# Normaliser products of a linear-attention block: full-array products interleaved with a projection, against 64x64 quarters in two groups

## The chip, the cores and the metric

The kernel runs on the 8 NeuronCores of one Trainium2 chip, one batch element per core, with no exchange between cores. The metric is the device time of the slowest core in microseconds (us). Before the change the median of 3 runs is 1656.85 us (1655.44 to 1913.05).

## What is computed

Each core takes x of one batch element (8192 tokens, 1024 features) through a linear-attention layer and a gated feed-forward layer, each with a layer norm ahead and a layer norm plus residual behind. All biases are inputs. Cut to what matters:

```
h   = layernorm(x)
q,k,v = h@Wq+bq, h@Wk+bk, h@Wv+bv             # 16 heads of 64
qp  = relu(q @ rw[head]) + EPS                # 64 features a head
kp  = relu(k @ rw[head]) + EPS
kv  = sum over tokens of kp^T v               # 64x64 a head
norm = qp . (sum over tokens of kp)           # one number per token and head
out = (qp @ kv) / (norm + EPS)
x   = x + layernorm(out @ Wo + bo)
h   = layernorm(x);  hp = h of the token before
xr, xk = mu_r*h + (1-mu_r)*hp, mu_k*h + (1-mu_k)*hp
r   = sigmoid(xr @ W_r^T);  ka = relu(xk @ W_k^T)^2
x   = x + layernorm(r * (ka @ W_v^T))
```

## The kernel before

The program has two parts. The first (to about 515 us) folds weights and runs over all tokens once to collect the key sums. The second walks the 8192 tokens in NT = 16 tiles of 512 tokens; i is the tile and c one of NCH = 8 chunks of 128 features (two heads each). Activations of a tile stand transposed, features on the partitions and 512 tokens along the free axis.

Each engine has its own program, written out by hand in the order in which it runs, and the engines meet at named semaphores (`wait_ge`, `then_inc`). Nothing is scheduled by a tool: an instruction at the head of an engine's queue holds back all behind it.

TensorE's order in a middle tile i is: four `o_b` (attention output of tile i, one for each 128 tokens), four `v_b` (feed-forward value product of tile i-1), eight `q_b` (query features of tile i+1), then eight `k_b` (feed-forward key product of tile i) with the eight normaliser products `n_b` of tile i+1 between them, then four `r_b` (gate of tile i). `o_b`, `v_b` and `r_b` go through the helper `big` (L316), 16 matmuls each; `q_b` is L440 and `k_b` L593, 8 matmuls a chunk. In the first and last tile the `k_b` are cut into token halves (L585).

The normaliser of chunk c is one matmul (L447, `n_chunk`). Its weights `ksbd[:, c, :]` are 128x128 and hold the key sums of the chunk's two heads, each spread over a 64x64 diagonal block; the two other 64x64 blocks are zeros. Its moving side is `qn[:, c, :]` (the relu of the query features, 128 x 512 tokens), and its result lands in one PSUM bank, the sum of a head repeated on that head's 64 partitions.

ScalarE (ACT in the profile) evicts the query chunks (`q_out`, L1211) and, in `n_out`, takes the logarithm of each normaliser bank with a bias `cB` (L1222) and then `exp(-log)` (L1225) into a reciprocal slot `rcp[:, c % 2, :]` in region RKA. All its functions but the sigmoid (L1344) stand in one table; the sigmoid needs a table load before and after (L1338, L1346). VectorE (DVE) evicts the key chunks (`kr_of`, relu, L999), squares them (`ks_of`, L1005), and multiplies `qn` by the reciprocal (`q_norm`, L880). `f_of` (L936) evicts the value product; `d_of`, `xk_of` and `xr_of` (L950, L967, L987) mix tokens; `out_of` (L958) ends a tile.

PSUM has eight banks. Banks 0 to 3, as two pairs, serve `o_b`, `v_b` and `r_b`; banks 4 to 6 go round between the `q_b`, `k_b` and `n_b` of a tile, so a `k_b` waits until the bank's last product is evicted. Region RKB (4 KB) holds `h2tok`, from which the transposing DMA of the feed-forward input reads.

Of the kernel before, what the change touches and what calls it, by code (L numbers as in the profile page):

```python
# [14 lines left out]
NCH = 8  # L15
# [27 lines left out]
def build_program(S, NT):  # L43
# [80 lines left out]
    with ExitStack() as ctx:  # L124
# [37 lines left out]
        cB = e(nc.sbuf_tensor("cB", [128, NCH], F32))  # L162
        lneps = e(nc.sbuf_tensor("lneps", [128, 1], F32))
# [61 lines left out]
        rcp = f32(RKA).rearrange("p (n t) -> p n t", n=2)  # L225
# [18 lines left out]
        def staging(n):  # L244

            if n < 8:
                return stg[:, n, :], sem["wst%d" % n], 16
            if n % 2 == 0:
                return boB[:, :], sem["wstB"], 16 * (n // 2 - 3)
            if n < 23:  # L250
                return stgC, sem["wstC"], 16 * (n // 2 - 3)
            return boB[:, :], sem["wstB"], 16 * 9

# [36 lines left out]
        def tensor(pe):  # L290
# [252 lines left out]
            def q_b(i, c):  # L543

                if c >= 3:
                    pe.wait_ge(sem["qr"], 8 * i + c - 2)
                elif i == 1:
                    if c < 2:
                        pe.wait_ge(sem["qr"], 7 + c)
                    else:  # L550
                        pe.wait_ge(sem["nl"], 7)
                elif c == 1:
                    pe.wait_ge(sem["kr"], 8 * (i - 1))
                else:
                    pe.wait_ge(sem["nl"], 8 * i - 1 + c // 2)
                q_chunk(i, c, 4 + c % 3)

            def k_b(i, c):
# [9 lines left out]
                if i + 1 < NT:  # L568
                    if c < 2:
                        pe.wait_ge(sem["qr"], 8 * (i + 1) + 6 + 2 * c)  # L570
                    else:
                        pe.wait_ge(sem["nl"], 8 * (i + 1) + c - 1)
                elif c >= 3:
                    pe.wait_ge(sem["kr"], 8 * i + c - 2)
                else:
                    pe.wait_ge(sem["nl"], 8 * (i + 1))
                    pe.wait_ge(sem["kr"], 8 * i)
                b = 4 + (2 * c + 2) % 3
                if halved(i):

                    sl = slice(256 * (c // 4), 256 * (c // 4) + 256)
                    for j in range(2):
                        e = 2 * (c % 4) + j
                        for kd in range(NCH):
                            ins = pe.matmul(  # L585
                                bank(b)[:, 256 * j:256 * j + 256],
                                WF[:, kd, e * 128:(e + 1) * 128],
                                xk[:, kd, sl],
                                start=(kd == 0), stop=(kd == NCH - 1))
                    ins.then_inc(sem["pkf"], 1)  # L590
                    return
                for kd in range(NCH):
                    ins = pe.matmul(bank(b), WF[:, kd, c * 128:(c + 1) * 128],  # L593
                                    xk[:, kd, :],
                                    start=(kd == 0), stop=(kd == NCH - 1))
# [25 lines left out]
            for i in range(NT):  # L621
# [13 lines left out]
                for c in range(NCH):  # L635
                    k_b(i, c)
                    if i + 1 < NT:
                        n_b(i + 1, c)
# [6 lines left out]
        def vector(v):  # L645
# [231 lines left out]
            def q_norm(i, c):  # L877
                v.wait_ge(sem["rcp"], 8 * i + c + 1)
                v.wait_ge(sem["pn"], 8 * i + c + 1)
                v.scalar_tensor_tensor(qn[:, c, :], qn[:, c, :], EPS,  # L880
                                       rcp[:, c % 2, :], OP.add, OP.mult
# [110 lines left out]
            def kr_of(i, c):  # L992
# [3 lines left out]
                p = bank(4 + (2 * c + 2) % 3)  # L996
# [10 lines left out]
            for i in range(NT):  # L1007
# [55 lines left out]
                if 0 < i < NT - 1:  # L1063
                    for c in range(NCH):
                        kr_of(i, c)
                        if c > 0:
                            ks_of(i, c - 1)
                            q_norm(i + 1, c - 1)
                    q_norm(i + 1, 7)
                    ks_of(i, 7)  # L1070
# [13 lines left out]
        def scalar(sc):  # L1084
# [129 lines left out]
            def n_out(i, c, b):  # L1214
                n = 8 * i + c
                sc.wait_ge(sem["pn"], n + 1)
                if n == 0:
                    sc.wait_ge(sem["cB"], 1)
                    sc.wait_ge(sem["lo"], 1)
                if n >= 2:  # L1220
                    sc.wait_ge(sem["qn"], n - 1)
                sc.activation(rcp[:, c % 2, :], bank(b), AF.Ln,  # L1222
                              bias=cB[:, c:c + 1]).then_inc(sem["nl"], 1)
                sc.wait_ge(sem["nl"], n + 1)
                sc.activation(rcp[:, c % 2, :], rcp[:, c % 2, :], AF.Exp,  # L1225
# [4 lines left out]
            for c in range(NCH):  # L1230
                n_out(0, c, 6 + c % 2)
# [50 lines left out]
            def kr_of(i, c):  # L1282
                sc.wait_ge(sem["pkf"], 8 * i + c + 1)
                if c == 0:
                    sc.wait_ge(sem["pvf"], 4 * i)
                sc.activation(kunit(i, c), bank(4 + (2 * c + 2) % 3
                                                ).rearrange(
# [14 lines left out]
            for i in range(NT):  # L1302
# [12 lines left out]
                if i == 0:  # L1315
                    for c in range(2, NCH):
                        q_out(1, c, 4 + c % 3)
                elif i + 1 < NT:
# [16 lines left out]
                if i + 1 < NT:  # L1335
                    for c in range(NCH):
                        n_out(i + 1, c, 4 + (2 * c + 3) % 3)
# [282 lines left out]
```

## Time and profile before

| what | value |
|---|---|
| median of 3 runs | 1656.85 us |
| the profiled execution's own time | 1655.15 us |
| its span on the slowest core | 1653.6 us |
| spans of the 8 cores | 1644.9 to 1653.6 us |
| mean granted clock of TensorE by core | 0.993 to 0.995 |
| TensorE busy | 1595.6 us, 96% of the span |
| VectorE busy | 1125.4 us, 68% |
| ScalarE busy | 864.3 us, 52% |
| GpSimd busy | 334.2 us, 20% |

In timelines a row gives the start, the length, the engine and line, the operation with what it writes and reads, and how many like it were merged. The shown length of a matmul (0.38 us for 512 columns) includes its modelled way through the array; the next one starts earlier, so the spacing of starts is what counts. The same holds for two instructions in a row on ScalarE or VectorE that do not depend on each other.

### The profile page before, as it was taken

The page shows a single profiled execution, that of the slowest core. Times are in us where ns is not written, and L with a number is a line of the kernel's source. Part 1 is how long each engine was busy: PE and PEld are TensorE (multiplying, and loading weights), DVE is VectorE, ACT ScalarE, POOL GpSimd, SP SyncE. Part 2 cuts the span into 40 slices and gives each one's busy share as a digit, 9 for nine tenths or more (in the row PEclk, how much of TensorE's full clock was granted, in tenths as well). Part 3 has the DMA queues.
Part 4 walks back from the last instruction along what each step waited for, and adds up shares of the span by engine and source line. Part 5 has one row for each costly group of instructions (what it writes and reads, how often), then busy time and mean ns, then how long its engine had stood idle before and what let it go on. Part 6 is the DMA issues. An engine that isn't in the chain of part 4 may idle for free.

```text
span 1653.6 us, 25599 instructions; the slowest of 8 cores (1644.9 to 1653.6 us)
## 1 busy us (share of the span) xinstructions
PE 1595.6 (96%) x7526; PEld 743.9 (45%) x7676; DVE 1125.4 (68%) x1770; ACT 864.3 (52%) x1503; POOL 334.2 (20%) x286
## 2 busy tenths in 40 slices
PE   4989999999999999999999999999999999999996
PEld 2434444444444544444444444444444444444452
DVE  5956776777556675867657685675867658685683
ACT  4512222221106575766657675675766657575664
POOL 1523333433452202020120202102020120202000
PEclk9999999999999999999999999999999999999998
DMA  9796557864848415242342424324242342424212
GB/s 250 207 146 156 105 109 178 120 167 129 106 78 167 70 27 134 52 127 55 112 134 42 126 45 134 102 59 134 52 128 62 105 134 45 126 41 128 83 46 102
DMA packets 123384, 178.68 MB, mean 108 GB/s; under 512 B 81008, under 2 KB 81008, under 8 KB 123248
## 3 DMA queue, kind: packets, MB, share of 16 engines
q1 hardware_dynamic: 101280, 134.52, 29.4%
q0 software_dynamic: 13712, 42.47, 16.7%
q10 hardware_dynamic: 8256, 0.03, 0.5%
q8 instruction: 66, 1.08, 0.3%
q14 instruction: 70, 0.57, 0.1%
HBM read 168.58 MB, written 33.59 MB: 122 GB/s over the span
## 4 chain that ended last, share of the span: by engine, by line
PE 88%; DMA 3%; DVE 3%; issue 2%; ACT 2%; POOL 1%; DVEq 0%; SPq 0%; ACTq 0%; POOLq 0%
PE PS L316 38%; PE PS L440 12%; PE PS L593 12%; PE PS L347 11%; PE PS L333 11%; DMA RT<-xt 2%; PE PS L447 2%; DMA RST<-wkT 1%; PE PS L585 1%; POOL RKA L1384 1%; DVE bst L679 1%; ACT junk L1252 1%; ACT junk L1238 0%; DVE RYF L724 0%; PE PS L510 0%
## 5 line engine op out<-in xcount | busy, mean ns | idle before, releaser
L333 PE MATMUL PS<-RW,RT 128*128 128x512 bf16 x999 | 239.6, 382 | 8.1 <-DMA RT<-xt 6.4
L316 PE MATMUL PS<-RST,RV 128*128 128x512 bf16 x1002 | 222.1, 379 | 2.7 <-DVE RV L987 1.6
L316 PE MATMUL PS<-RWC,RW 128*128 128x512 bf16 x1003 | 222.5, 379 | 2.0 <-DVE RYF L936 1.0
L905 DVE TENSOR_TENSOR RYF<-PS,boB 128x1024 f32<-128x1024 f32 x64 | 78.4, 1225 | 213.8 <-PE PS L316 200.4
L316 PE MATMUL PS<-RWO,RT 128*128 128x512 bf16 x989 | 219.2, 379 | 1.1
L440 PE MATMUL PS<-RT,RWQ 128*128 128x512 bf16 x941 | 209.8, 379 | 1.9 <-DVE RV L748 0.9
L593 PE MATMUL PS<-RV,RST 128*128 128x512 bf16 x878 | 209.9, 379 | 0.9
L1384 POOL TENSOR_TENSOR RKA<-RKA,RYF 128x512 f32<-128x512 f32 x128 | 148.3, 1159 | 260.0 <-DVE RYF L733 255.2
L1399 POOL TENSOR_TENSOR RT<-RT,rB 128x1024 bf16<-128x1024 bf16 x60 | 126.4, 2129 | 300.3 <-DVE RYF L958 281.9
L333 PEld LDWEIGHTS PS<-RW,RT 128*128 128x128 bf16 x1024 | 100.1, 98 | 127.2 <-issue 10.1
L724 DVE SCALAR_TENSOR_TENSOR RYF<-PS,rstd,RKB 128x512 bf16<-128x512 f32 x128 | 95.9, 749 | 88.6 <-PE PS L333 87.0
L316 PEld LDWEIGHTS PS<-RST,RV 128*128 128x128 bf16 x1024 | 100.1, 98 | 122.3 <-issue 2.0
L316 PEld LDWEIGHTS PS<-RWC,RW 128*128 128x128 bf16 x1024 | 100.1, 98 | 122.0 <-issue 1.4
L316 PEld LDWEIGHTS PS<-RWO,RT 128*128 128x128 bf16 x1008 | 98.6, 98 | 118.9
L1366 POOL DMA_DIRECT2D RT<-xt x62 | 34.8, 563 | 571.4 <-PE PS L440 536.6
L440 PEld LDWEIGHTS PS<-RT,RWQ 128*128 128x128 bf16 x960 | 93.7, 98 | 113.6 <-issue 1.0
L593 PEld LDWEIGHTS PS<-RV,RST 128*128 128x128 bf16 x896 | 87.7, 98 | 105.7
L1344 ACT ACTIVATE RW<-PS 128x1024 bf16<-128x1024 f32 x64 | 65.6, 1025 | 129.2 <-PE PS L316 119.5
L999 DVE TENSOR_SCALAR RW<-PS 128x512 bf16<-128x512 f32 x120 | 83.0, 692 | 69.1 <-PE PS L593 66.9
L1211 ACT ACTIVATE RT<-PS,bqF 128x512 bf16<-128x512 f32 x128 | 84.2, 681 | 81.8 <-PE PS L440 80.4
L347 PE MATMUL PS<-RYF,RV 128*128 128x512 bf16 x502 | 120.7, 381 | 1.8 <-ACT RV L1149 1.3
L1222 ACT ACTIVATE RKA<-PS,cB 128x512 f32<-128x512 f32 x128 | 87.9, 687 | 62.2 <-PE PS L447 60.1
(133 smaller groups left out, 2041.4 us busy)
## 6 DMA issues: line engine op xcount, KB each, us to landing
RX<-x SPq DMA_DIRECT2D x128, 512.0 KB, 8.8
out<-RYF SPq DMA_DIRECT2D x64, 512.0 KB, 7.3
RT<-xt POOLq DMA_DIRECT2D x62, 512.0 KB, 9.1
RST<-wkT SPq DMA_DIRECT2D x8, 512.0 KB, 16.0
rB<-rsd SPq DMA_DIRECT2D x16, 256.0 KB, 4.2
boB<-wo SPq DMA_DIRECT2D x5, 512.0 KB, 5.0
boB<-wqT SPq DMA_DIRECT2D x4, 512.0 KB, 7.3
RWO<-wqT SPq DMA_DIRECT2D x4, 512.0 KB, 13.0
```

Of the source, the lines that this page charges most:

```text
L316: ins = pe.matmul(p[:, half * 512:(half + 1) * 512], lhs(kd), rhs(kd, half), start=(kd == 0), stop=(kd == NCH - 1))
L333: ins = pe.matmul(p, XT[j % 3][:, kd, i * 128:(i + 1) * 128], WP[:, kd, sl], start=(kd == 0), stop=(kd == NCH - 1))
L347: ins = pe.matmul(p, H[s // 2 % 2][:, t, d * 128:(d + 1) * 128], KP[:, t, sl], start=(t == 0), stop=(t == GS - 1))
L440: ins = pe.matmul(bank(b), WQ[:, kd, c * 128:(c + 1) * 128], (h1T1 if i == 1 else h1T)[:, kd, :], start=(kd == 0), stop=(kd == NCH - 1))
L593: ins = pe.matmul(bank(b), WF[:, kd, c * 128:(c + 1) * 128], xk[:, kd, :], start=(kd == 0), stop=(kd == NCH - 1))
L724: v.scalar_tensor_tensor(KP[:, t, sl], bank(bank_no("K", k)), rstd[:, u:u + 1], bkB[:, sl], OP.mult, OP.add).then_inc(sem["kst"], 1)
L905: v.tensor_tensor(YF[:, s % 2, :], pair(s % 2), boB[:, :], OP.add).then_inc(sem["ye"], 1)
L999: v.tensor_scalar(kunit(i, c), p, 0.0, None, OP.max).then_inc(sem["kr"], 1)
L1211: sc.activation(qn[:, c, :], bank(b), AF.Relu, bias=bqF[:, c:c + 1]).then_inc(sem["qr"], 1)
L1222: sc.activation(rcp[:, c % 2, :], bank(b), AF.Ln, bias=cB[:, c:c + 1]).then_inc(sem["nl"], 1)
L1384: g.tensor_tensor(kac[:, sl], kac[:, sl], KP[:, k % 8, sl], OP.add).then_inc(sem["kacc"], 1)
L1399: g.tensor_tensor(buf[:, sl, :], buf[:, sl, :], rB[:, :].unsqueeze(1).broadcast_to([128, 2, TT]), OP.mult).then_inc(sem["h1s"], 1)
```

## The change

From the second tile on (i >= 1), the eight normaliser matmuls of a tile become sixteen of 64 rows by 64 columns, in two groups of eight. A group covers two pairs p of chunks (2p and 2p+1). In a pair the four matmuls stand in the four quarters of the array: rows y (which half of the partitions, thus which head of a chunk) and columns h (which half of the partitions of the result). Only the diagonal blocks of `ksbd` are read. Row half y writes to bank `n_bank(p, y)`, that is 6 and 7 for even p and 2 and 3 for odd p. The column half is chosen as `h ^ y`, so the two heads of a chunk lie in different banks and in different halves of the partitions. One semaphore count is given for a pair, not for a chunk.

ScalarE therefore takes two logarithms of 64 partitions for each chunk (`n_quad`), each from the half bank where it lies to the half of the slot where it belongs, and one `exp` over 128 partitions as before. The biases in the new arrangement are in `cX`, made once by four small copies (`n_bias`) in tile 0. The reciprocal slots are four: two in RKA, two in RKB.

The first group stands behind `k_b(i, 0)`, the second behind `k_b(i, 4)`; both have new waits. Group 0 waits for the query chunks up to 5, for all logarithms of the tile before and for the last `f_of` of the tile before. Group 1 waits until the eight half logarithms of group 0 are done. `k_b` now uses banks 4, 5, 0, 1, 4, 5, 4, 5 (in the last tile 4 to 7 in turn), and its waits follow. `r_b(i, 1)`, which writes banks 2 and 3, waits for all sixteen logarithms. On VectorE `q_norm` stands one chunk later behind the `kr_of`s in middle tiles.

The core of the diff:

```diff
-        rcp = f32(RKA).rearrange("p (n t) -> p n t", n=2)
+        rcp = [f32(R).rearrange("p (n t) -> p n t", n=2) for R in (RKA, RKB)]
...
+        def n_bank(p, y):
+            return bank((6, 2)[p % 2] + y)
+        def k_bank(i, c):
+            if i == NT - 1:
+                return bank(4 + c % 4)
+            return bank((4, 5, 0, 1, 4, 5, 4, 5)[c])
...
                 if i + 1 < NT:
                     if c < 2:
-                        pe.wait_ge(sem["qr"], 8 * (i + 1) + 6 + 2 * c)
+                        pe.wait_ge(sem["qr"], 8 * (i + 1) + 7 + c)
+                    elif c < 4:
...
+                            pe.wait_ge(sem["fe"], 4 * (i - 1) + 3)
                     else:
-                        pe.wait_ge(sem["nl"], 8 * (i + 1) + c - 1)
+                        pe.wait_ge(sem["kr"], 8 * i + (1, 2, 5, 6)[c - 4])
...
-            def n_b(i, c):
-
-                if c == 0:
-                    pe.wait_ge(sem["qr"], 8 * i + 7)
-                else:
-                    pe.wait_ge(sem["kr"], 8 * (i - 1) + c)
-                n_chunk(i, c, 4 + (2 * c + 3) % 3)
+            def n_b(i, g):
+                pe.wait_ge(sem["qr"], 8 * i + (6 if g == 0 else 8))
+                if g == 1:
+                    pe.wait_ge(sem["nl"], n_end(i - 1) + 8)
+                else:
+                    pe.wait_ge(sem["nl"], n_end(i - 1))
...
+                        pe.wait_ge(sem["fe"], 4 * (i - 1))
+                for p in (2 * g, 2 * g + 1):
+                    for y in range(2):
+                        rs = slice(64 * y, 64 * y + 64)
+                        for h in range(2):
+                            c = 2 * p + (h ^ y)
+                            ins = pe.matmul(
+                                n_bank(p, y)[64 * h:64 * h + 64, :],
+                                ksbd[rs, c, rs], qn[rs, c, :],
+                                start=True, stop=True)
+                    ins.then_inc(sem["pn"], 1)
...
+                if s == 1 and i + 1 < NT:
+                    pe.wait_ge(sem["nl"], n_end(i + 1))
...
+            def n_quad(i, c):
+                p = c // 2
+                sc.wait_ge(sem["pn"], p_end(i, p))
...
+                for y in range(2):
+                    h = (c % 2) ^ y
+                    hs = slice(64 * h, 64 * h + 64)
+                    sc.activation(rslot(i, c)[64 * y:64 * y + 64, :],
+                                  n_bank(p, y)[hs, :], AF.Ln,
+                                  bias=cX[hs, 2 * p + y:2 * p + y + 1]
+                                  ).then_inc(sem["nl"], 1)
+                sc.wait_ge(sem["nl"], n_end(i - 1) + 2 * c + 2)
+                sc.activation(rslot(i, c), rslot(i, c), AF.Exp,
+                              scale=-1.0).then_inc(sem["rcp"], 1)
```

On TensorE, the last middle tile reads before the change, from its query projection (RWQ) over the key chunks (RST) and the normalisers (RRW) to the gate product; the other middle tiles read the same:

```order
549 L440 MATMUL PS<-RT,RWQ 128x512 x64
550 L593 MATMUL PS<-RV,RST 128x512 x8
551 L447 MATMUL PS<-RT,RRW 128x512
552 L593 MATMUL PS<-RV,RST 128x512 x8
553 L447 MATMUL PS<-RT,RRW 128x512
554 L593 MATMUL PS<-RV,RST 128x512 x8
555 L447 MATMUL PS<-RT,RRW 128x512
556 L593 MATMUL PS<-RV,RST 128x512 x8
557 L447 MATMUL PS<-RT,RRW 128x512
```

After the change a middle tile reads there (the line numbers are those of the changed kernel; L622 is the old L593, L643 the new normaliser, L339 the old L316):

```order
417 L463 MATMUL PS<-RT,RWQ 128x512 x64
418 L622 MATMUL PS<-RV,RST 128x512 x8
419 L643 MATMUL PS<-RT,RRW 64x512 x8
420 L622 MATMUL PS<-RV,RST 128x512 x32
421 L643 MATMUL PS<-RT,RRW 64x512 x8
422 L622 MATMUL PS<-RV,RST 128x512 x24
423 L339 MATMUL PS<-RST,RV 128x512 x64
```

Eight single matmuls, one behind each key chunk, became two bursts of eight, behind the first key chunk and behind the fifth.

On VectorE the same place reads before the change, with L999 `kr_of`, L1005 `ks_of` and L880 `q_norm`:

```order
1099 L999 TENSOR_SCALAR RW<-PS 128x512 x2
1100 L1005 TENSOR_TENSOR RW<-RW 128x512
1101 L880 SCALAR_TENSOR_TENSOR RT<-RT,RKA 128x512
1102 L999 TENSOR_SCALAR RW<-PS 128x512
1103 L1005 TENSOR_TENSOR RW<-RW 128x512
1104 L880 SCALAR_TENSOR_TENSOR RT<-RT,RKA 128x512
```

and after it, with L1044, L1050 and L925 in their places:

```order
1099 L1044 TENSOR_SCALAR RW<-PS 128x512 x2
1100 L1050 TENSOR_TENSOR RW<-RW 128x512
1101 L1044 TENSOR_SCALAR RW<-PS 128x512
1102 L1050 TENSOR_TENSOR RW<-RW 128x512
1103 L925 SCALAR_TENSOR_TENSOR RT<-RT,RKA 128x512
1104 L1044 TENSOR_SCALAR RW<-PS 128x512
```

The first multiplication by a reciprocal moved behind one more eviction and one more square; the count of instructions is the same.

## Rows read from the trace of the kernel before

**Rows 1.** The page: busy shares of the span, and TensorE's clock in 40 slices.

```profile
PE 1595.6 (96%) x7526; PEld 743.9 (45%) x7676; DVE 1125.4 (68%) x1770; ACT 864.3 (52%) x1503; POOL 334.2 (20%) x286
...
PEclk9999999999999999999999999999999999999998
```

**Rows 2.** Waits of TensorE: total us, times, longest.

```profile
PE PS L316 <- DVE RV L987: 1.6, 1, 1.6
...
PE PS L447 <- ACT RKA L1222: 0.4, 1, 0.4
```

**Rows 3.** Timeline, TensorE in a middle tile: start, length, line, operation.

```profile
1002.76 13.98 PE L316 MATMUL PS<-RWO,RT 128*128 128x512 bf16 x63
...
1044.20 1.89 PE L593 MATMUL PS<-RV,RST 128*128 128x512 bf16 x8
...
1045.93 0.38 PE L447 MATMUL PS<-RT,RRW 128*128 128x512 bf16 x1
...
1059.74 13.98 PE L316 MATMUL PS<-RST,RV 128*128 128x512 bf16 x63
...
1073.55 11.82 PE L316 MATMUL PS<-RWO,RT 128*128 128x512 bf16 x53
```

**Rows 4.** Weight loads of the normaliser, and two one-column matmuls with their own weights.

```profile
L447 PEld LDWEIGHTS PS<-RT,RRW x128: 95/98/98, 499.0 to 1554.9; 128*128 128x128 bf16 x128
...
487.24 0.16 PE L386 MATMUL PS<-ones,RW 128*128 128x1 bf16 x1
...
487.26 0.16 PE L383 MATMUL PS<-ones,RW 128*128 128x1 bf16 x1
```

**Rows 5.** Timeline, ScalarE in the same middle tile.

```profile
1037.33 1.25 ACT L1211 ACTIVATE RT<-PS,bqF 128x512 bf16<-128x512 f32 x2
...
1045.91 0.20 ACT L1299 ACTIVATE ssf<-ssf 128x2 f32<-128x2 f32 x1
...
1046.46 0.69 ACT L1222 ACTIVATE RKA<-PS,cB 128x512 f32<-128x512 f32 x1 [0.35 <-PE PS L447]
1047.24 0.63 ACT L1225 ACTIVATE RKA<-RKA 128x512 f32<-128x512 f32 x1
...
1061.49 1.28 ACT L1338 ACT_TABLE_LOAD   x1
...
1063.51 1.02 ACT L1344 ACTIVATE RW<-PS 128x1024 bf16<-128x1024 f32 x1 [0.74 <-PE PS L316]
```

**Rows 6.** Timeline, tile 0's normalisers, where logarithm and exp follow without a gap.

```profile
512.11 0.68 ACT L1222 ACTIVATE RKA<-PS,cB 128x512 f32<-128x512 f32 x1
512.88 0.63 ACT L1225 ACTIVATE RKA<-RKA 128x512 f32<-128x512 f32 x1
513.42 0.67 ACT L1222 ACTIVATE RKA<-PS,cB 128x512 f32<-128x512 f32 x1
...
513.15 0.38 PE L447 MATMUL PS<-RT,RRW 128*128 128x512 bf16 x1 [0.42 <-ACT RKA L1222]
```

**Rows 7.** Timeline, VectorE: half-partition and full operations, last `f_of`, one key chunk.

```profile
497.30 0.68 DVE L868 TENSOR_TENSOR RKB<-RKA,PS 64x512 bf16<-64x512 f32 x1 [3.62 <-PE PS L361]
...
1030.80 1.23 DVE L936 SCALAR_TENSOR_TENSOR RYF<-PS,RW 128x1024 f32<-128x1024 f32 x1 [1.60 <-PE PS L316]
...
1050.09 0.69 DVE L999 TENSOR_SCALAR RW<-PS 128x512 bf16<-128x512 f32 x1 [0.32 <-PE PS L593]
...
1050.69 0.41 DVE L1005 TENSOR_TENSOR RW<-RW 128x512 bf16<-128x512 bf16 x1
1051.03 0.69 DVE L880 SCALAR_TENSOR_TENSOR RT<-RT,RKA 128x512 bf16<-128x512 bf16 x1
```

**Rows 8.** Timeline, end of the key chunks of tile 0.

```profile
560.52 0.69 DVE L999 TENSOR_SCALAR RW<-PS 128x512 bf16<-128x512 f32 x1
...
562.48 0.69 DVE L999 TENSOR_SCALAR RW<-PS 128x512 bf16<-128x512 f32 x1
...
564.19 13.97 PE L316 MATMUL PS<-RST,RV 128*128 128x512 bf16 x63 [1.60 <-DVE RV L987]
```

More of the change, by code:

```diff
@@ L252, in staging, with rslot, n_end, p_end @@
             return boB[:, :], sem["wstB"], 16 * 9
+        def rslot(i, c):
+            return rcp[c // 2 % 2 if i > 0 else 0][:, c % 2, :]
+        def n_end(i):
+            return 8 + 16 * i
+        def p_end(i, p):
+            return 8 + 4 * (i - 1) + p + 1
+        def n_bank(p, y):
[4 more added lines that the diff above has]
+            return bank((4, 5, 0, 1, 4, 5, 4, 5)[c])
         def halved(i):
@@ L592, in k_b @@
                 for kd in range(NCH):
-                    ins = pe.matmul(bank(b), WF[:, kd, c * 128:(c + 1) * 128],
+                    ins = pe.matmul(p, WF[:, kd, c * 128:(c + 1) * 128],
                                     xk[:, kd, :],
@@ L636, in tensor @@
                     k_b(i, c)
-                    if i + 1 < NT:
-                        n_b(i + 1, c)
+                    if i + 1 < NT and c in (0, 4):
+                        n_b(i + 1, c // 4)
                 for s in range(NSUB):
@@ L1067, in vector @@
                             ks_of(i, c - 1)
-                            q_norm(i + 1, c - 1)
+                        if c > 1:
+                            q_norm(i + 1, c - 2)
+                    ks_of(i, 7)
+                    q_norm(i + 1, 6)
                     q_norm(i + 1, 7)
-                    ks_of(i, 7)
                 else:
@@ L1212, in q_out, with n_out @@
                               bias=bqF[:, c:c + 1]).then_inc(sem["qr"], 1)
[L1214 to L1217, printed above, removed]
+            def n_out(c, b):
+                sc.wait_ge(sem["pn"], c + 1)
+                if c == 0:
                     sc.wait_ge(sem["cB"], 1)
                     sc.wait_ge(sem["lo"], 1)
-                if n >= 2:
-                    sc.wait_ge(sem["qn"], n - 1)
-                sc.activation(rcp[:, c % 2, :], bank(b), AF.Ln,
+                if c >= 2:
+                    sc.wait_ge(sem["qn"], c - 1)
+                sc.activation(rslot(0, c), bank(b), AF.Ln,
@@ L1223, in n_out, with n_bias @@
                               bias=cB[:, c:c + 1]).then_inc(sem["nl"], 1)
-                sc.wait_ge(sem["nl"], n + 1)
-                sc.activation(rcp[:, c % 2, :], rcp[:, c % 2, :], AF.Exp,
+                sc.wait_ge(sem["nl"], c + 1)
+                sc.activation(rslot(0, c), rslot(0, c), AF.Exp,
+                              scale=-1.0).then_inc(sem["rcp"], 1)
+            def n_bias():
+                for y in range(2):
+                    for h in range(2):
+                        k = h ^ y
+                        sc.activation(cX[64 * h:64 * h + 64, y:NCH:2],
+                                      cB[64 * y:64 * y + 64, k:NCH:2],
+                                      AF.Copy).then_inc(sem["cX"], 1)
@@ new lines, in n_quad @@
+            def n_quad(i, c):
+                p = c // 2
+                sc.wait_ge(sem["pn"], p_end(i, p))
+                if c == 0:
+                    sc.wait_ge(sem["dd"], 4 * i)
+                    if i == 1:
+                        sc.wait_ge(sem["cX"], 4)
+                if c >= 4:
+                    sc.wait_ge(sem["qn"], 8 * i + c - 3)
+                elif c == 0:
+                    sc.wait_ge(sem["qn"], 8 * i)
+                for y in range(2):
+                    h = (c % 2) ^ y
[6 more added lines that the diff above has]
+                sc.activation(rslot(i, c), rslot(i, c), AF.Exp,
@@ L1230, in scalar @@
             for c in range(NCH):
-                n_out(0, c, 6 + c % 2)
+                n_out(c, 6 + c % 2)
                 if c + 3 < NCH:
@@ L1317, in scalar @@
                         q_out(1, c, 4 + c % 3)
+                    n_bias()
                 elif i + 1 < NT:
```

32 lines of the change are left out of this document (19 added, 13 removed), and 2 rows, old and new, of the table SEMS.

## The prediction, made before the changed kernel ran

> **What bounds the kernel now.** I read the page first. TensorE is busy 96% of the span, the next engine 68%, and the granted clock stands near full (the 2.4 GHz level) in every slice [rows 1]. Then the waits of TensorE: in the 16 tiles it waits for another engine hardly at all; the largest entries there are single waits of 1.6 us and less, one of them at the seam of tile 0 [rows 2]. Then the timeline of a middle tile. From one attention output to the next is 1073.55 - 1002.76 = 70.79 us. In that time TensorE runs 5 x 64 + 8 = 328 matmuls of 512 columns, so one takes 70.79 / 328 = 0.216 us, start to start, with no gap in the tile [rows 3]. A middle tile is therefore worth its number of matmul slots times 0.216 us, plus whatever the change adds between them. ScalarE and VectorE have room, but they stand in series behind the normalisers, and they matter if TensorE comes to wait for them.
>
> **What the change removes on TensorE.** Eight slots go, 8 x 0.216 = 1.73 us a tile. In their place are four pairs with four quarter matmuls each. If the quarters of a pair run side by side, a pair takes one slot, so 4 x 0.216 = 0.86 us, and 0.86 us a tile is saved. No row shows a matmul on part of the array, so this stays bounded: side by side in all four quarters (0.86 us saved), two by two (8 slots, nothing saved), or one after another (16 slots, 1.73 us lost). I take the first: no two quarters are the same part of the array, and the two row halves write to different PSUM banks. Issue does not stand against it, since matmuls that each have weights of their own started 0.02 to 0.03 us apart [rows 4], and a group has only eight.
>
> The Trainium skill, "TensorE: Matmul & The Clock Gate", Part 3 (Packing small matmuls), says that quarters overlap and that a packed set spans one matmul plus some 4 ns for each further tile. By it a pair would cost 12 ns more than a slot, 0.05 us a tile. No run here shows it so far.
>
> **What the change adds on TensorE.** The array changes its layout four times a tile: into quarters and back, for each group. The trace has no such switch. The low bound is nothing. For the high bound, the array empties and the next weights are loaded in the open: a 512-column matmul is shown 0.38 us long where the next starts after 0.216, so 0.16 us of way out [rows 3], and a load is 0.098 us [rows 4], together 0.26 us. I take 0.16 us, the emptying alone, as loads run ahead elsewhere in this trace, and call it D.
>
> The Trainium skill, "TensorEngine Tiling (Array Packing)", Tiling Modes, speaks against the change here: a change of tiling mode drains TensorE. By that rule the four switches are not free, and the case below in which they cost nothing falls away; the price in the sum is from the rows.
>
> **ScalarE's chain, and the new wait of group 1.** This is the place where the change adds a wait that may bind. Positions are those of the tile in [rows 3, 5]. TensorE reaches group 0 at 1045.93. Before, the first logarithm started 0.53 us after its matmul (1046.46), with ScalarE free since about 1046.11 [rows 5]; now it is 1046.46 + D. A chunk then costs three operations. I price a half logarithm like a full one, since the free length is the same: on VectorE 64 x 512 took 0.68 us, 128 x 512 0.69 [rows 7]. Two independent ones are 1.25 - 0.69 = 0.56 us apart [rows 5]; the exp follows its logarithm by 0.77, and the next logarithm follows the exp by 0.54 [rows 6]. That is 1.87 us a chunk. The eighth half logarithm ends 3 x 1.87 + 0.56 + 0.69 = 6.86 us after the first begins, at 1053.32 + D. TensorE started 0.36 us after the logarithm that it waited for had ended (512.79 to 513.15) [rows 6], so group 1 can start at 1053.68 + D. Without the wait it would start at 1045.93 + D + 0.43 + D + 32 x 0.216 + D = 1053.27 + 3D. With D = 0.16 these are 1053.84 and 1053.75: a stall of 0.1 us. While TensorE waits, the array empties anyway, so wait and switch overlap: with D = 0 the stall is 0.41 us, with D = 0.26 none. Behind the waiting matmul stand `k_b(i, 5)` and all the rest of TensorE's program, so a stall is paid in full.
>
> **The other waits I cost at nothing.** Group 0 and `k_b(i, 2)` wait for `f_of`, whose last ended at 1032, 13 us early [rows 7]. Group 0's query chunks and the old logarithms are long done. After group 1, ScalarE starts its first logarithm at 1053.84 + 0.53 = 1054.37, the last ends at 1054.37 + 6.17 + 0.69 = 1061.2, and the last exp at about 1061.9. `r_b(i, 1)`, which now waits for the last logarithm, comes at 1054.4 + 24 x 0.216 + 16 x 0.216 = 1063.1, so there is 1.8 us of cover. The table load (1.28 us [rows 5]) then ends at 1063.2, the first sigmoid ends at about 1064.5, and `r_b(i, 2)` wants it at 1066.5. That is 2 us of cover. VectorE has 0.60 + 0.34 + 0.69 = 1.63 us a chunk [rows 7] against 1.73 of TensorE, and its last `q_norm` ends some 0.4 us later than now; `o_b` needs it 10 us later. The extra work of ScalarE, 15 tiles x 8 x 0.56 = 67 us, lies beside TensorE. `k_b` in new banks waits for evictions at least two chunks old.
>
> **Tile 0** (normalisers of tile 1) gains nothing. There VectorE sets the pace, one key chunk in 562.48 - 560.52 = 1.96 us with the gate's mixing between, and TensorE waits 1.60 us for it afterwards [rows 8]. What TensorE saves it waits longer. The four small copies lie in that slack. The last tile has no normalisers. That leaves 14 tiles.
>
> **The sum.** Saved 0.86; four switches 0.64; stall 0.1; net 0.12 us a tile, 1.7 us in 14 tiles. From the profiled execution's 1655.15 that gives 1653.5. The median shown (1656.85) stands 1.7 us above it, and the lowest run (1655.44) 0.3 above; I stay with the profiled execution.
>
> **Rivals.**
> - *Switches free, chance 0.2.* D = 0, with the stall of 0.41: 0.45 a tile, 6.3 us, 1649. If the wait doesn't bind either, 12 us, 1643. For it: weight loads run ahead of matmuls everywhere. Against: the layout is one for the array as a whole.
> - *Switches dear, 0.13.* D = 0.26: 4 x 0.26 - 0.86 = 0.18 lost, +2.5 us, 1657.7. For it: after a change of layout the load has nothing to hide behind.
> - *Quarters overlap only two by two, or the loads go in series, 0.12.* Two by two: nothing saved, 0.64 lost, 14 x 0.64 = 9 us, 1664. Sixteen loads of 0.098 in series would be 1.57 us a tile, 0.16 saved, +6.7 us, 1662. Two matmuls of a pair read the same 64 partitions at two places at once, and no row shows that this goes at full speed.
> - *Group 1 waits for the logarithms in earnest, 0.08.* This ends slower than before. It decides from the point at which the chain exceeds TensorE's 7.3 us by more than about 0.2. If two half logarithms are 0.77 apart, like dependent ones [rows 6], instead of 0.56, the eighth ends 4 x 0.21 = 0.84 later, the stall is 0.94, and the tile loses 0.64 + 0.94 - 0.86 = 0.72: +10 us, 1665. For it: cover is nil at this place. Against: the two halves touch different partitions and banks.
> - *Quarters one after another, 0.04.* 1.73 + 0.64 = 2.37 lost, +33 us, 1688. Then the change doesn't do what it says.
>
> The forecast itself has 0.43, its own range 1650 to 1657.
>
> **How the numbers follow.** About 2% is what a measurement of this kernel can tell from no change, that is 33 us. All cases but the last lie within it, and no case saves more than 12 us. So faster 0.01, same 0.94, slower 0.05 (the serial case, and a little for a stall larger than priced). The range goes from the free switches without stall (1643) to a little over the stall in earnest and the two by two (1668); it leaves out the serial case and the tails of others.
>
> **What the profile after would show.** Middle tiles 70.7 us long instead of 70.79. Quarter matmuls in fours with starts close together, and 0.43 us from the first of a group to the last plus 0.2. A gap of 0.16 us beyond the slot ahead of each group and behind it. Group 1 starting 7.75 us after group 0, within 0.4 us of the end of the eighth half logarithm. Half logarithms 0.69 us long and 0.56 apart. Tile 0 unchanged in length, with a wait at `r_b` of more than 1.6 us. The prediction is wrong in its main step if starts in a group are 0.1 us or 0.2 us apart, or if the tile is shorter by 0.4 us or longer by 0.2.

## The result and the profile after

The changed kernel takes 1667.37 us (median of 7 runs, lowest 1662.98); the kernel before 1656.85. The ratio of the two is 1.0051, with a 95% interval of 1.0039 to 1.0063: slower by half a percent, some 8 us, and clear of noise, though far within 2%. The profiled execution took 1667.44 us. Its slowest core (7) is 1665.9 us long and the others 1657.9 to 1661.1; core 7 began its tiles at 521.9 us, the others at 514.0 to 518.5, so it was late by some 6 us in a part that the change does not touch, and the cores' median, 1660 against 1652 us before, is the fairer reading of a single profile. In some executions, of either kernel, the cores of one die ran at a lower clock; ratios leave those out, and tiles below are read on cores at full clock.

TensorE in the page of after, then its waits (total us, times, longest), which answer to [rows 1, 2]:

```profile
PE 1601.0 (96%) x7796; PEld 735.0 (44%) x7796; DVE 1126.0 (68%) x1770; ACT 941.8 (57%) x1627; POOL 333.5 (20%) x286
```

```profile
PE PS L329 <- DVE RWC L703: 22.0, 8, 10.9
PE PS L643 <- ACT RKB L1298: 12.1, 15, 0.8
PE PS L356 <- DMA RT<-xt: 9.5, 3, 6.3
PE PS L339 <- DVE RV L1032: 2.1, 1, 2.1
```

The new entry is the second: 15 waits of the quarter products (L643) for a half logarithm (L1298), 0.8 us each, one in every tile that has normalisers. The share of busy time hides it (96% as before). TensorE's timeline in a middle tile of after, to lay beside [rows 3]:

```profile
1011.77 13.98 PE L339 MATMUL PS<-RWO,RT 128*128 128x512 bf16 x64
...
1053.21 1.89 PE L622 MATMUL PS<-RV,RST 128*128 128x512 bf16 x8
1055.03 0.63 PE L643 MATMUL PS<-RT,RRW 64*64 64x512 bf16 x8
1055.59 7.08 PE L622 MATMUL PS<-RV,RST 128*128 128x512 bf16 x32
1063.48 0.63 PE L643 MATMUL PS<-RT,RRW 64*64 64x512 bf16 x8 [0.81 <-ACT RKB L1298]
1064.03 5.35 PE L622 MATMUL PS<-RV,RST 128*128 128x512 bf16 x24
...
1083.04 13.98 PE L339 MATMUL PS<-RWO,RT 128*128 128x512 bf16 x64
```

The tile is 1083.04 - 1011.77 = 71.27 us long, 0.48 more than before. The eight matmuls of group 0 are shown in 0.63 us, so eight starts lie within 0.63 - 0.38 = 0.25 us: the quarters do run side by side. The key chunk before them ends its slots at 1053.21 + 8 x 0.216 = 1054.94, and the next begins at 1055.59, so the group with both switches costs 0.65 us, where four full-array slots cost 0.86. Up to group 1 the change gains. Then group 1 starts 8.45 us after group 0.

ScalarE in another middle tile, from the first half logarithm of group 0 on; the quarter products started at 1126.30:

```profile
1126.93 1.39 ACT L1298 ACTIVATE RKA<-PS,cX 64x512 f32<-64x512 f32 x2 [0.54 <-PE PS L643]
1128.41 0.63 ACT L1303 ACTIVATE RKA<-RKA 128x512 f32<-128x512 f32 x1
1129.07 1.39 ACT L1298 ACTIVATE RKA<-PS,cX 64x512 f32<-64x512 f32 x2
1130.55 0.63 ACT L1303 ACTIVATE RKA<-RKA 128x512 f32<-128x512 f32 x1
1131.09 1.37 ACT L1298 ACTIVATE RKB<-PS,cX 64x512 f32<-64x512 f32 x2
1132.55 0.63 ACT L1303 ACTIVATE RKB<-RKB 128x512 f32<-128x512 f32 x1
1133.21 1.39 ACT L1298 ACTIVATE RKB<-PS,cX 64x512 f32<-64x512 f32 x2
...
1134.74 0.63 PE L643 MATMUL PS<-RT,RRW 64*64 64x512 bf16 x8 [0.80 <-ACT RKB L1298]
```

ScalarE waits for no other engine between these. Two half logarithms take 1.39 us together, one after the other with no overlap (0.70 apart), where two full-width evictions took 1.25 [rows 5]. A chunk is 2.14, 2.02 and 2.12 us long, start to start. The eighth logarithm ends at 1134.60, 7.67 us after the first began, and TensorE goes on 0.14 us later.

### The profile page after: what moved, and what is told of

Same layout as the page of the kernel before. It is cut to its first block, busy times and chain, and to the rows that moved or that the text cites. A ratio compares the mean times of both kernels' runs of the same rounds, so it can differ in the third digit from the quotient of the medians.

```text
span 1665.9 us, 25931 instructions; the slowest of 8 cores (1657.9 to 1665.9 us)
## 1 busy us (share of the span) xinstructions
PE 1601.0 (96%) x7796; PEld 735.0 (44%) x7796; DVE 1126.0 (68%) x1770; ACT 941.8 (57%) x1627; POOL 333.5 (20%) x286
## 4 chain that ended last, share of the span: by engine, by line
PE 81%; ACT 7%; DMA 5%; issue 4%; DVE 2%; POOL 1%; DVEq 0%; ACTq 0%; SPq 0%; POOLq 0%
PE PS L339 38%; PE PS L463 13%; PE PS L356 11%; PE PS L370 11%; PE PS L622 6%; DMA RT<-xt 4%; ACT RKA L1298 3%; ACT RKB L1298 2%; DMA RST<-wkT 1%; PE PS L614 1%; PE PS L643 1%; POOL RKA L1462 1%; ACT junk L1330 1%; ACT junk L1316 0%; PE PS L533 0%
## 5 line engine op out<-in xcount | busy, mean ns | idle before, releaser
L356 PE MATMUL PS<-RW,RT 128*128 128x512 bf16 x1024 | 244.1, 384 | 9.6 <-DMA RT<-xt 9.5
L339 PE MATMUL PS<-RST,RV 128*128 128x512 bf16 x1024 | 223.6, 379 | 2.1 <-DVE RV L1032 2.1
L339 PE MATMUL PS<-RWC,RW 128*128 128x512 bf16 x1024 | 223.8, 379 | 0.7 <-DVE RYF L981 0.7
L339 PE MATMUL PS<-RWO,RT 128*128 128x512 bf16 x1008 | 220.2, 379 | 0.0
L622 PE MATMUL PS<-RV,RST 128*128 128x512 bf16 x896 | 200.5, 379 | 0.0
L339 PEld LDWEIGHTS PS<-RST,RV 128*128 128x128 bf16 x1024 | 100.1, 98 | 122.7 <-issue 2.3
L339 PEld LDWEIGHTS PS<-RWC,RW 128*128 128x128 bf16 x1024 | 100.1, 98 | 121.7 <-issue 1.1
L339 PEld LDWEIGHTS PS<-RWO,RT 128*128 128x128 bf16 x1008 | 98.6, 98 | 118.9
L1044 DVE TENSOR_SCALAR RW<-PS 128x512 bf16<-128x512 f32 x120 | 82.9, 691 | 88.1 <-PE PS L622 81.9
L622 PEld LDWEIGHTS PS<-RV,RST 128*128 128x128 bf16 x896 | 85.4, 98 | 110.6 <-issue 11.5
L370 PE MATMUL PS<-RYF,RWC 128*128 128x512 bf16 x512 | 120.8, 379 | 0.0
```

Of the source, the lines that this page charges most:

```text
L339: ins = pe.matmul(p[:, half * 512:(half + 1) * 512], lhs(kd), rhs(kd, half), start=(kd == 0), stop=(kd == NCH - 1))
L356: ins = pe.matmul(p, XT[j % 3][:, kd, i * 128:(i + 1) * 128], WP[:, kd, sl], start=(kd == 0), stop=(kd == NCH - 1))
L370: ins = pe.matmul(p, H[s // 2 % 2][:, t, d * 128:(d + 1) * 128], KP[:, t, sl], start=(t == 0), stop=(t == GS - 1))
L622: ins = pe.matmul(p, WF[:, kd, c * 128:(c + 1) * 128], xk[:, kd, :], start=(kd == 0), stop=(kd == NCH - 1))
L1044: v.tensor_scalar(kunit(i, c), p, 0.0, None, OP.max).then_inc(sem["kr"], 1)
```

## The experiments

The theory after this reading (A): the quarter products gain 0.42 us a tile, and the wait at group 1 costs 0.9, because ScalarE's half logarithms lose the overlap that full ones have. The rival (B): the quarters and the switches cost the time, and the wait is only where it is booked. All short diffs are against the changed kernel unless said otherwise. Tiles are measured between the same operations of two neighbouring middle tiles.

**One logarithm a chunk.**

```diff
-                for y in range(2):
-                    h = (c % 2) ^ y
...
+                sc.activation(rslot(i, c), n_bank(p, c % 2), AF.Ln,
+                              bias=cX[:, c:c + 1]
+                              ).then_inc(sem["nl"], 2)
```

> Takes away half of ScalarE's added work and leaves all of TensorE's change: each chunk has one logarithm over 128 partitions of one of its pair's two banks instead of two half logarithms from both (the reciprocals then mix heads of a pair; the rest is computed as before). Theory A (the new stall ahead of group 1 is ScalarE's chain, and the quarter products themselves gain): a chunk costs ScalarE 0.77 + 0.54 = 1.31 us, the fourth logarithm pair is done long before TensorE comes, no wait on ScalarE at group 1, middle tile 70.79 - 0.42 = 70.37 us, time against before 0.996 (1650 us). Rival B (the quarters and the layout switches themselves cost the time, and the shown wait is only where it is booked): the tile stays at 71.2 us, ratio 1.004 to 1.006.

Measured: the profiled execution took 1648.91 us, where the lowest of the kernel before beside it was 1655.31; there is no ratio with an interval for this run, nor for e2, e3, e4, e8, e9, e10 and e12, which are read by their tiles alone. TensorE's timeline:

```profile
1011.10 13.98 PE L339 MATMUL PS<-RWC,RW 128*128 128x512 bf16 x64
...
1040.54 0.63 PE L643 MATMUL PS<-RT,RRW 64*64 64x512 bf16 x8
1041.10 7.08 PE L622 MATMUL PS<-RV,RST 128*128 128x512 bf16 x32
1048.11 0.63 PE L643 MATMUL PS<-RT,RRW 64*64 64x512 bf16 x8
...
1081.49 13.98 PE L339 MATMUL PS<-RWC,RW 128*128 128x512 bf16 x64
```

The tile is 70.39 us long, and the wait is gone with the same quarters and the same four switches. B falls. The change on TensorE alone is worth 70.79 - 70.39 = 0.40 us a tile.

**Why half logarithms are 0.70 us apart.** Five kernels with two logarithms a chunk differ only in the partitions and in where the results land. Each changes the one `sc.activation`, with its bias to match. The lines below are a summary and not a diff: what is written, then what is read. `ys` is `64 * y:64 * y + 64`, and `lnb` is scratch memory. The reciprocals of these kernels, as those of e1, are not the right ones.

```text
e2:  rslot(i, c) if y else lnb[:, c % 2, :]          <- n_bank(p, y)          (128 wide)
e3:  rslot(i, c)[ys, :]                              <- n_bank(p, y)[ys, :]
e9:  (rslot(i, c) if y else lnb[:, c % 2, :])[0:64]  <- n_bank(p, y)[0:64, :]
e10: (lnb[:, c % 2, :] if y else rslot(i, c))[ys, :] <- n_bank(p, y)[ys, :]
e12: as e9, with [64:128]
```

Two full ones:

> Two logarithms a chunk as in the changed kernel, but each over all 128 partitions of its bank, without a shift of partitions (one of the two lands in scratch memory; the reciprocals mix heads). Asks why the half logarithms start 0.70 us apart where two full operations started 0.56 apart. If it is the halving or the shift: full ones start 0.56 to 0.58 apart, chunk 1.87 us, stall at group 1 about 0.1 us or none, tile 70.4 to 70.5 us. If two logarithms in a row never overlap: 0.70 apart, stall 0.8 us as in the changed kernel.

Halves without a shift:

> Half logarithms as in the changed kernel, but each read from the same partitions that it writes (the reciprocals of odd chunks belong to the other chunk of the pair). If the shift of partitions is what costs: all 0.56 to 0.58 apart, stall gone, tile 70.4 us. If it is the halving: 0.70 apart and 0.8 us of stall, tile 71.2 us. The changed kernel's even chunks have no shift, and their rows read like those of odd chunks, so I expect the halving.

Both halves on the lower partitions:

> Two half logarithms a chunk, both on partitions 0 to 63 of bank and slot (the upper halves of the reciprocals are left out). Parts two readings of the halving: if an operation on fewer than 128 partitions never overlaps the one before it, 0.70 apart as in the changed kernel and 0.8 us of stall; if it is the change from the lower to the upper partitions between two operations, the two of a chunk start 0.56 to 0.58 apart and only the step from and to the exp stays longer, stall 0.2 to 0.5 us.

Lower, then upper, into two places:

> Half logarithms from lower partitions to the slot's lower half, then from upper partitions to scratch memory (the slot's upper halves are left out). In the run with both halves on the lower partitions the two also wrote to two different places, which the changed kernel does not; this parts the two. If the step from lower to upper partitions costs: 0.70 apart, stall 0.8 to 0.95 us, tile 71.2 to 71.4 us. If it is that both write into one slot: 0.57 apart, tile 70.45 us.

Both on the upper partitions:

> Two half logarithms a chunk, both on partitions 64 to 127 (the lower halves of the reciprocals are left out). With both on 0 to 63 they were 0.57 apart, with one on each 0.70. If the step between different partitions is what costs, 0.57 within a chunk here, and longer steps only to and from the exp on 128 partitions; stall 0 to 0.5 us. If an operation that begins at partition 64 is what costs, 0.70 throughout, stall 0.8 to 0.95 us.

Measured, each from its own timelines:

| run | logarithms | two of a chunk apart, us | chunk, us | wait at group 1, us | tile, us |
|---|---|---|---|---|---|
| after | halves, one lower, one upper | 0.70 | 2.02 to 2.14 | 0.8 | 71.27 |
| e2 | full, full | 0.57 | 1.88 | 0.1, not booked | 70.49 |
| e3 | lower, upper, no shift | 0.70 | 2.14 | 0.94 | 71.41 |
| e9 | lower, lower | 0.57 | 1.87 | 0.07, not booked | 70.45 |
| e10 | lower, upper, two places | 0.70 | 2.14 | 0.94 | 71.39 |
| e12 | upper, upper | 0.59 | 2.00 | 0.40 | 70.87 |

The rows of e9 and of e10, one chunk each with the start of the next:

```profile
1043.98 0.67 ACT L1299 ACTIVATE junk<-PS,cX 64x512 f32<-64x512 f32 x1
1044.55 0.67 ACT L1299 ACTIVATE RKA<-PS,cX 64x512 f32<-64x512 f32 x1
1045.31 0.63 ACT L1305 ACTIVATE RKA<-RKA 128x512 f32<-128x512 f32 x1
1045.85 0.67 ACT L1299 ACTIVATE junk<-PS,cX 64x512 f32<-64x512 f32 x1
```

```profile
1049.68 0.68 ACT L1300 ACTIVATE RKA<-PS,cX 64x512 f32<-64x512 f32 x1 [0.55 <-PE PS L646]
1050.38 0.68 ACT L1300 ACTIVATE junk<-PS,cX 64x512 f32<-64x512 f32 x1
1051.16 0.63 ACT L1306 ACTIVATE RKA<-RKA 128x512 f32<-128x512 f32 x1
1051.81 0.68 ACT L1300 ACTIVATE RKA<-PS,cX 64x512 f32<-64x512 f32 x1
```

Neither the halving (e9) nor the shift (e3) costs anything, and I had expected the halving. What costs is the change from one half of the partitions to the other between two operations, 0.13 us: the overlap with the operation before is lost. In e3 and e10 the change is from the lower half to the upper; in the odd chunks of the changed kernel the first logarithm reads the upper half and the second the lower, and they are 0.70 to 0.71 apart as well. The step from an exp to the next logarithm is 0.54 in e9 and 0.65 to 0.66 in e3, e10 and e12; in the changed kernel it is 0.54 behind odd chunks, whose last half logarithm read the lower partitions, and 0.66 behind even ones, whose last read the upper. So it goes, in these rows, with what was read just before the exp. e2 has the work of the changed kernel on double the partitions, at the pitch that I had forecast, and its group 1 starts 7.67 us after group 0 (1043.24 to 1050.91) where a kernel without any stall has 7.57 (the regrouped one below): 0.1 us of stall, as the forecast had priced.

The Trainium skill, "ScalarE: Activation LUTs", What ACT_TABLE_LOAD costs, states that ScalarE instructions one behind the other overlap by about 93 ns. Here full or lower-only ones overlap by 0.10 to 0.12 us (0.67 to 0.69 long, 0.57 apart) and upper-only ones by 0.09, and the overlap is absent where the partitions change.

**Half logarithms alone, in the kernel before.** Its `n_out` takes the logarithm by two halves; the products are those of before:

```diff
-                sc.activation(rcp[:, c % 2, :], bank(b), AF.Ln,
-                              bias=cB[:, c:c + 1]).then_inc(sem["nl"], 1)
+                for y in range(2):
+                    ys = slice(64 * y, 64 * y + 64)
+                    ins = sc.activation(rcp[ys, c % 2, :], bank(b)[ys, :],
+                                        AF.Ln, bias=cB[ys, c:c + 1])
+                ins.then_inc(sem["nl"], 1)
```

> One part of the change alone, on the kernel before: the full-array products stay, and only the logarithms of tiles 0 to 15 are taken by halves. If half logarithms cost ScalarE 0.70 + 0.78 + 0.66 = 2.14 us a chunk against TensorE's 1.94 in this stretch, ScalarE sets the pace of the key chunks, each round 0.2 us longer less the slack at the start: 0.9 to 1.6 us a tile, tile 71.7 to 72.4 us. If ScalarE's half logarithms did not matter: 70.79 us.

Measured: a tile of 1077.30 - 1005.39 = 71.91 us, 1.12 more than before, in the stretch of the key chunks:

```profile
1054.47 0.38 PE L447 MATMUL PS<-RT,RRW 128*128 128x512 bf16 x1
1054.87 1.89 PE L593 MATMUL PS<-RV,RST 128*128 128x512 bf16 x7
1056.60 0.38 PE L447 MATMUL PS<-RT,RRW 128*128 128x512 bf16 x1
```

A round is 2.13 us here, ScalarE's pace, instead of 1.94. This part of the change costs time by itself in either layout.

**Can the wait be dodged on TensorE's side?** Group 1 behind key chunk 5, not 4:

```diff
-                    if i + 1 < NT and c in (0, 4):
-                        n_b(i + 1, c // 4)
+                    if i + 1 < NT and c in (0, 5):
+                        n_b(i + 1, c // 5)
```

> Group 1 one key chunk later (behind the sixth). Asks whether the stall can be dodged on TensorE's side alone. By theory A the wait at group 1 goes, but ScalarE's chain of 16 half logarithms and 8 exps (about 17 us) now starts its second half 0.7 us later than before, while the second gate product still waits for the last logarithm: a stall of 0.5 to 1.2 us appears there, tile 70.9 to 71.6 us. If that wait has cover: 70.4 us.

Measured: a tile of 1091.94 - 1020.53 = 71.41 us, no better than the changed kernel. The wait has moved, not gone:

```profile
1067.77 10.52 PE L339 MATMUL PS<-RST,RV 128*128 128x512 bf16 x48 [0.86 <-ACT RKB L1298]
```

That is the second gate product, which writes banks 2 and 3. ScalarE's chain as a whole is too long for the place that it has.

**Start the chain earlier.** Group 0 ahead of all key chunks, and the four small operations of the tile's last norm behind the fourth chunk's logarithms:

```diff
+                if i + 1 < NT:
+                    n_b(i + 1, 0)
                 for c in range(NCH):
                     k_b(i, c)
-                    if i + 1 < NT and c in (0, 4):
-                        n_b(i + 1, c // 4)
+                    if i + 1 < NT and c == 4:
+                        n_b(i + 1, 1)
...
                     for c in range(NCH):
                         n_quad(i + 1, c)
+                        if i > 0 and c == 3:
+                            rstd_f(i - 1, 0)
+                            rstd_f(i - 1, 1)
```

> Leaves ScalarE's chain as long as in the changed kernel but starts it earlier: group 0 ahead of the first key chunk, and the four small norm operations behind the fourth chunk's logarithms. The chain starts about 1.5 us earlier relative to the key chunks, and TensorE reaches group 1 no sooner, so theory A gives no stall at group 1 or r_b(1), tile 70.4 us, ratio 0.996. Rival B: 71.2 us and 1.005. A third: the stall moves on to the gate products, 70.6 to 71.0 us.

Measured: ratio to the kernel before 0.9953 (0.9926 to 0.9981), 1652.74 us; the tile 70.39 us, no wait in it.

**Shorten the chain.** The four half logarithms of a pair first, the two that write lower partitions ahead of the two that write upper ones, and then both exps:

```diff
-            def n_quad(i, c):
+            def n_pair(i, p):
...
+                for y in range(2):
+                    for h in (y, 1 - y):
...
+                for k in range(2):
+                    sc.wait_ge(sem["nl"], n_end(i - 1) + 4 * p + 3 + k)
+                    sc.activation(rslot(i, c + k), rslot(i, c + k), AF.Exp,
+                                  scale=-1.0).then_inc(sem["rcp"], 1)
```

> The same work as the changed kernel in another order on ScalarE: for a pair of chunks first the four half logarithms (both that write the lower partitions, then both that write the upper), then the two exps. Theory A (the stall at group 1 is ScalarE's chain, made long by half logarithms 0.70 apart when the partitions alternate, and by exps that wait for the logarithm just before them): a pair costs about 0.57 + 0.70 + 0.57 + 0.6 + 2 x 0.55 = 3.5 us in place of 4.28, the eighth logarithm of group 0 ends 6.0 to 6.3 us after the first starts in place of 7.7, no stall, middle tile 70.4 us, time against the kernel before 0.996 (1649 to 1650 us). Even if every half logarithm stays 0.70 apart, the pair is 3.9 us and the stall is gone. Rival B (the layout switches or the quarters take the time): 71.2 us a tile and 1.005.

Measured: ratio 0.9958 (0.9932 to 0.9984); the tile 1070.91 - 1000.52 = 70.39 us. TensorE's two groups, then ScalarE:

```profile
1043.78 0.63 PE L643 MATMUL PS<-RT,RRW 64*64 64x512 bf16 x8
...
1051.35 0.63 PE L643 MATMUL PS<-RT,RRW 64*64 64x512 bf16 x8
```

```profile
1044.41 2.81 ACT L1298 ACTIVATE RKA<-PS,cX 64x512 f32<-64x512 f32 x4 [0.54 <-PE PS L643]
1047.25 1.15 ACT L1305 ACTIVATE RKA<-RKA 128x512 f32<-128x512 f32 x2
1048.30 2.79 ACT L1298 ACTIVATE RKB<-PS,cX 64x512 f32<-64x512 f32 x4
1051.12 1.15 ACT L1305 ACTIVATE RKB<-RKB 128x512 f32<-128x512 f32 x2
```

All four half logarithms are still 0.71 us apart: the first two both write lower partitions but read different ones, the middle two both read upper ones but write different ones. So a change on either side costs, and the 0.57 that I had expected for two of the steps was wrong; the case that I had added, every step at 0.70 and a pair of 3.9 us, is what came. A pair takes 3.89 us, not 4.16, and the gain is all at the exps: the first starts 0.71 behind the last logarithm instead of 0.78 behind its own, and the steps behind the two exps are 0.52 and 0.53 where they were 0.66 and 0.54. The eighth logarithm ends 6.68 us after the first began, at 1051.09, and TensorE starts group 1 at 1051.35 without a wait.

**Sort in the exps.** Logarithms over full banks into scratch memory, then four exps by halves into the slots; group 1 needs only four logarithms:

```diff
+                for y in range(2):
+                    sc.activation(lnb[:, y, :], n_bank(p, y), AF.Ln,
+                                  bias=cX[:, 2 * p + y:2 * p + y + 1]
+                                  ).then_inc(sem["nl"], 1)
...
+                        ins = sc.activation(
+                            rslot(i, c)[64 * y:64 * y + 64, :],
+                            lnb[64 * h:64 * h + 64, y, :], AF.Exp,
+                            scale=-1.0)
```

> The other way round: logarithms over full banks (two a pair, into scratch memory), the exps by halves from there into the slots, which does the re-sorting. The banks are free after 4 logarithms of group 0, about 5 us after its first, so no stall at group 1: tile 70.4 us, ratio 0.996. The exps by halves are 0.70 apart, a pair takes 0.57 + 0.78 + 4 x 0.70 = 4.2 us, and the last one ends near the first sigmoid, where 0 to 0.5 us may be lost.

Measured: a tile of 70.39 us, no wait, and the first sigmoid in time. The ratio is 0.9989 (0.9965 to 1.0014). The tile says what the two runs before say; by the times alone this one is not told from the kernel before, and the forecast of 0.996 lies just outside the interval. Why its time falls short of its tile is not shown. The exps by halves:

```profile
1041.75 2.56 ACT L1307 ACTIVATE RKA<-junk 64x512 f32<-64x512 f32 x4
```

They are 0.63 long and (2.56 - 0.63) / 3 = 0.64 apart, again without overlap, where the full ones of the regrouped kernel are 0.52 apart. Each step here changes the half that is read or written, so the loss is not one of logarithms or of PSUM alone.

**What a switch of layout costs.** On the regrouped kernel, four groups of one pair:

```diff
-                if g == 1:
-                    pe.wait_ge(sem["nl"], n_end(i - 1) + 8)
+                if g > 0:
+                    pe.wait_ge(sem["nl"], n_end(i - 1) + (0, 0, 4, 8)[g])
...
-                for p in (2 * g, 2 * g + 1):
+                for p in (g,):
...
-                    if i + 1 < NT and c in (0, 4):
-                        n_b(i + 1, c // 4)
+                    if i + 1 < NT and c % 2 == 0:
+                        n_b(i + 1, c // 2)
```

> Measures the layout switches by doubling them: the regrouped logarithms of the run before (no stall), but four groups of one pair, behind key chunks 0, 2, 4 and 6. A group of two pairs takes 0.65 us between two key chunks, 0.43 of it streaming, so a group's two switches cost 0.22 us. If that price is per group: groups take 0.43 to 0.44 us each, the tile 70.37 + 2 x 0.22 = 70.8 us, time as before the change (ratio 0.999 to 1.001). If the 0.22 us is instead the price of the quarters themselves (0.056 for each pair beyond its slot and so on): groups take 0.33 us, tile unchanged at 70.4 us, ratio 0.996.

Measured: ratio 1.0002 (0.9978 to 1.0027), a tile of 1069.21 - 998.35 = 70.86 us.

```profile
1039.79 1.89 PE L622 MATMUL PS<-RV,RST 128*128 128x512 bf16 x8
1041.61 0.41 PE L643 MATMUL PS<-RT,RRW 64*64 64x512 bf16 x4
1041.96 3.63 PE L622 MATMUL PS<-RV,RST 128*128 128x512 bf16 x16
```

A group of one pair takes 1041.96 - 1041.52 = 0.44 us, one of two pairs 0.65. The difference is the price of a pair of chunks, 0.21 us, one slot of 0.216 within rounding, and what is left, 0.22 us, is the price of two switches for either size. Four groups give all of the gain back.

## Why the prediction was wrong

The forecast was 1653.5 us, a gain of 0.12 us a tile, in a range of 1643 to 1668. The median of 1667.37 lies inside that range, near its upper end, but the time went the other way, by 0.48 us a tile, which is 6.7 us in 14 tiles. The prediction itself had named a tile longer by 0.2 us as a sign that its main step is wrong.

- **Quarters side by side, a pair one slot:** held (0.65 and 0.44 us a group; eight starts within 0.25 us).
- **Switches at 0.16 us:** mis-sized. Two of them together are 0.22, so 0.44 a tile instead of 0.64. The Trainium skill, "TensorEngine Tiling (Array Packing)", Tiling Modes, has a change of mode drain TensorE; the trace agrees in that a switch is not free, and a drain itself no row shows.
- **The step that failed is the price of ScalarE's chain:** "I price a half logarithm like a full one" and "two independent ones are 1.25 - 0.69 = 0.56 us apart". The length was right (0.68), the spacing was not: 0.70, and 0.66 instead of 0.54 behind an exp half of the time. The 0.56 came from full-width evictions, where nothing changes partitions. The chain became 7.67 us, not 6.86, and at a place where I had written the cover as nil, all of the excess was paid. The excess is 4 x 0.14 between the halves and 2 x 0.12 behind exps. The wait for the eighth logarithm cost 8.44 - 7.57 = 0.87 us (the distance of the groups in after, against that in the regrouped kernel).
- **From logarithm to TensorE 0.36 us:** it was 0.14. Without this error on the other side the stall would have been 0.2 us more. Half of it was lost again ahead of the chain: the first half logarithm started 0.63 us after its group (1126.30 to 1126.93), not 0.53.
- **The sum as it should stand:** four slots saved 0.86, switches 0.44, stall 0.87, so 0.45 lost; measured 0.48. What my chain would have given, e9 shows: its eighth logarithm ends 6.86 us after its first begins, as I had forecast, and its tile is 70.45 us with 0.07 of stall, so the gain would be 0.34 and not 0.12. That its stall, and the 0.1 of e2, match the 0.1 that I had written is luck: 0.63 + 6.86 + 0.14 against 7.57 in place of my 0.53 + 6.86 + 0.36 against 7.66.
- **The rival "group 1 waits in earnest"** was the right mechanism. I had it at 0.08, with "the two halves touch different partitions" written down as a reason against; it was the cause. Its price, 0.94 us of stall, was near, in part by luck: it took every pair of halves to be 0.77 apart and left the steps behind the exps as they were. Its switches were too dear.
- **Other waits at nothing, tile 0 without gain:** held. Tile 0 from its first key chunk to the gate is 18.26 us before, 18.37 after, with a wait of 2.05 us for VectorE in place of 1.60 [rows 8]. After group 1 the gate product did not wait in the changed kernel. But the cover of the second one was 1.0 us and not 1.8: in the tile of ScalarE's rows above, the sixteenth half logarithm ends at 1142.98, and the second gate product was due at 1140.49 + 16 x 0.216 = 1143.95. With the second group one key chunk later, e4 used that cover up.

Of the whole, 14 x 0.48 = 6.7 us is accounted for; the ratio's interval is 6.5 to 10.4 us. In the two profiled executions the cores' median spans differ by 8 us. The 14 middle tiles are longer by 0.47 to 0.48 us on average, on every core. The first tile takes 60.5 to 62.6 us on the cores of either kernel, and the time from the start of the last tile to the end is 0.3 us shorter after (84.0, before 84.3). The tiles begin at 509.0 to 517.3 us before and at 514.0 to 521.9 after, 1.6 us later by the median. That part the change does not touch, and the cores of one execution differ in it by 8 us, so the 1.6 us may be chance. What stays open is the mechanism of the 0.13 us on ScalarE: the runs show that it follows the change of partitions, and not why. Nor do they show why the step behind an exp on all 128 partitions goes with what was read before that exp (0.66 in e12 though both neighbours are on the upper half, 0.54 in e9).

## What to carry to other kernels

Where an engine off the critical path gets more instructions of half the width, price the spacing of the very sequence (same partitions or not, dependent or not), and not only the length of one; where the cover is written down as nil, every error of that price is paid in full and the case belongs among the likely ones. Packing small products into quarters pays by the group: two slots or more saved against 0.22 us for the two switches. And before moving work between engines, try the order within the engine: logarithms of a pair first and exps after took the wait away with the same set of instructions, and turned 1.005 into 0.996.

## What the runs showed of the hardware

- Two layout switches of TensorE around a group of quarter products cost 0.22 us at the 2.4 GHz level, for both sizes of group that were run (0.65 us for two pairs, 0.44 for one).
- Four matmuls of 64 x 64 weights and 512 columns, one in each quarter of the array, take the time of one full-array matmul (0.65 - 0.44 = 0.21 us, a slot is 0.216).
- ScalarE logarithms on 512 columns from PSUM start 0.57 us apart when they stay on the same partitions, also when only the lower 64 of them are used (0.59 for the upper 64), and 0.70 us apart when they change between the lower and the upper 64, read or written. They are 0.67 to 0.69 us long, so alternation costs the same as losing all overlap. Exps from scratch memory in e7 behave alike: 0.63 long and 0.64 apart.
- TensorE started 0.14 us after the end of the logarithm that it waited for; it was 0.36 us in [rows 6], and the runs do not show why.
